# A decoder layer stack on one core: joined preparation of the attention, and later keys zeroed by GpSimd

## The chip, the core and the metric

The kernel runs on one NeuronCore of a Trainium2 chip. A core has a matrix engine (TensorE, PE in the profile), a vector engine (VectorE, DVE), an activation engine (ScalarE, ACT), a general engine (GpSimd, POOL) and an engine that only issues DMAs and waits (SyncE, SP). They run their own instruction streams and meet at semaphores. Matrix products land in PSUM, eight banks of 128 x 512 float32; everything else lies in SBUF. The metric is the device time of the whole program in microseconds (us).

## The reference, cut to what matters

The input is 2048 tokens of 128 channels. Four blocks follow, each adding to the stream: a causal attention, a feed-forward block with its own dense attention, a linear attention, and the same feed-forward block again.

```
def _L0_attn_a_ref(x, Wq, Wk, Wv, Wo):
    ...
    Q, K, V = (proj(Wq), proj(Wk), proj(Wv))
    attn = jnp.einsum('bhqd,bhkd->bhqk', Q, K) * SCALE
    causal = jnp.tril(jnp.ones((S, S), dtype=bool))
    attn = jnp.where(causal, attn, -jnp.inf)
    attn = jax.nn.softmax(attn, axis=-1)
    out = jnp.einsum('bhqk,bhkd->bhqd', attn, V)
    ...
def _L0_ffn_ref(x, ln1_g, ln1_b, Wqkv, bqkv, Wo, bo, ...):
    ...
    xn = _ln(x, ln1_g, ln1_b)
    qkv = xn @ Wqkv + bqkv
    ...
    attn = jax.nn.softmax(scores, axis=-1)
    ctx = jnp.einsum('bhqk,bkhd->bqhd', attn, v).reshape(b, s, d)
    x = x + ctx @ Wo + bo
    ...
x = x + _L0_attn_a_ref(_layernorm(x, axis=-1), ...)
x = x + _L0_ffn_ref(_layernorm(x, axis=-1), ...)
x = x + _L0_attn_b_ref(_layernorm(x, axis=-1), ...)
x = x + _L0_ffn_ref(_layernorm(x, axis=-1), ...)
```

There are 16 heads of 8 channels. The feed-forward block gets a normalised input and normalises it again, so its queries and keys come from a layer norm of a layer norm. After its attention come eight experts, of which each token takes one, and a shared one.

## The kernel before

The program is a row of closed blocks, with a barrier of all engines between them: setup, `prepare("a")`, `attention(True)`, `project_out`; `prepare("f")`, `attention(False)`, `project_out`, `experts`; `prepare("l")`, `linear_attention`, `project_out`; and the feed-forward sequence again. "Causal" below is the first attention, "dense" is that of the feed-forward block, which runs twice. Semaphores of a block that runs again are cleared ahead of it.

**Setup** loads the inputs with one DMA each (L187), makes constants on GpSimd, turns four weights on PE (L236) and zeroes a buffer in DRAM for the experts (L191). Everything after it waits for the first seven loads.

**Preparation** (L289 to L578) takes the tokens in four chunks of 512. It normalises (L259 to L282; twice over for "f"), turns each chunk so that channels lie on partitions (L437), and multiplies tokens by the weights in float32 (L451 queries and keys, L452 values). Each query and key value is then split into three bfloat16 parts whose sum is the float32 value: the first part (ACT, L495), what is left (GpSimd, L331), the second part (ACT, L499), the third (DVE, L390). Twelve DVE copies per chunk (L403) put the parts side by side in slots of 64 columns per head, so that one bfloat16 product over 64 rows gives an almost exact float32 score. PE turns the keys, a pair of heads at a time (L465, 128 per preparation), and ACT and DVE take them out of PSUM (L504, L410). The queries stay with tokens on partitions.

**Attention.** Queries come in 4 blocks of 512 tokens, heads in 4 quads; a block and a quad is a *group*, 16 groups in all. A group has one *step* per tile of 128 keys: 16 steps in the dense attention (256 in all), 4, 8, 12 or 16 in the causal one (160 in all). A step is four score products, one per head (PE, L600), four exponentials (ACT, L691), and four products with the values (PE, L616), which accumulate in bank 6. Scores pass through three PSUM banks; a bank is filled again once ACT has read it. The exponent needs the greatest score of each query, so every group is also gone through ahead of time in *units*: two heads, 128 queries, up to 512 keys (PE, L579), of which DVE takes the maximum (L643) from four further banks used in twos. Two units run beside each step. Before the first step lies a *prologue* that holds only units. When a group's units are done, DVE and GpSimd make minus the maximum in three bfloat16 parts (L650 to L668), which GpSimd writes into three columns of the query slots; the keys hold ones there. Queries are turned twice per group by PE (L635, 8 transposes) and taken out by ACT (L708): `qa` before the group's units and `qb`, with the maxima, two steps before its steps. At a group's end ACT keeps the sums (L697), PE turns them (L627), ACT takes them out (`ctx`, L705), DVE and GpSimd divide (L674, L682).

In the causal attention a step whose keys overlap the query block is *diagonal*: 64 of the 160 steps. Keys after the query get -1e30 added by two more products per head (L603), and likewise in the units (L582).

`attention_schedule` writes the order of units and jobs; each engine then walks the same list. `GAP` sets how many steps ahead the units lie.

## Time and profile before

| | us |
|---|---|
| Runs (three) | 2551.01, 2553.92, 2553.22; median 2553.22 |
| Profiled execution | 2556.06, its span 2554.3 |
| Setup | 0 to 36 |
| Preparation "a", causal prologue, causal steps | 36 to 95.3, to 114.9, to 555.4 |
| Preparation "f", dense prologue, dense steps (first) | 569.7 to 643.4, to 693.8, to 1349.5 |
| Experts (first) | 1363.2 to 1501.1 |
| Linear block | 1501.1 to 1612.0 |
| Preparation "f", dense prologue, dense steps (second) | 1612 to 1687.4, to 1738.1, to 2395.3 |

The times are those of the profiled execution, from the span's start. PE is busy 82% of the span, DVE 75%, ACT 66%, GpSimd 10%; in the dense steps PE reads 94%, but ends of its products are modelled, so its busy share there does not say that it sets the pace. The chain of waits on the page covers 6% of the span and does not name the loop.

### The profile page before, as it was taken

The page shows a single profiled execution, that of the slowest core. Times are in us where ns is not written, and L with a number is a line of the kernel's source. Part 1 is how long each engine was busy: PE and PEld are TensorE (multiplying, and loading weights), DVE is VectorE, ACT ScalarE, POOL GpSimd, SP SyncE. Part 2 cuts the span into 40 slices and gives each one's busy share as a digit, 9 for nine tenths or more (in the row PEclk, how much of TensorE's full clock was granted, in tenths as well). Part 3 has the DMA queues.
Part 4 walks back from the last instruction along what each step waited for, and adds up shares of the span by engine and source line. Part 5 has one row for each costly group of instructions (what it writes and reads, how often), then busy time and mean ns, then how long its engine had stood idle before and what let it go on. Part 6 is the DMA issues. An engine that isn't in the chain of part 4 may idle for free. (4 is left out here: it accounts for less than half of the span.)

```text
span 2554.3 us, 40906 instructions
## 1 busy us (share of the span) xinstructions
PE 2104.2 (82%) x15163; PEld 791.3 (31%) x15163; DVE 1918.0 (75%) x2557; ACT 1688.9 (66%) x3276; POOL 266.9 (10%) x445
## 2 busy tenths in 40 slices
PE   2688989974699999999987859448999999999687
PEld 1443323223122222222214744422222222222266
DVE  4678888817899999999934458789999999996233
ACT  1376868862188888888883433216888888888533
POOL 2100000003000000000002135210000000000122
PEclk9699999996599999999997989658999999999888
DMA  3000000000000000000001100000000000000111
GB/s 102 1 2 1 1 1 2 1 1 1 1 1 1 1 1 1 1 1 1 1 1 45 53 23 1 1 1 1 1 1 1 1 1 1 1 1 1 38 48 52
DMA packets 32045, 25.23 MB, mean 10 GB/s; under 512 B 4429, under 2 KB 28026, under 8 KB 31866
## 3 DMA queue, kind: packets, MB, share of 16 engines
q1 hardware_dynamic: 29818, 18.58, 2.5%
q0 software_dynamic: 2048, 4.20, 0.5%
q8 instruction: 120, 1.97, 0.3%
q14 instruction: 59, 0.48, 0.1%
HBM read 14.71 MB, written 7.86 MB: 9 GB/s over the span
## 5 line engine op out<-in xcount | busy, mean ns | idle before, releaser
L643 DVE TENSOR_REDUCE MX<-PS 128x2 f32<-128x1024 f32 (+2 forms) x1344 | 1531.9, 1182 | 175.7 <-PE PS L579 133.2
L691 ACT ACTIVATE AR<-PS 128x512 f32<-128x512 f32 (+2 forms) x2688 | 1355.3, 589 | 210.5 <-PE PS L600 174.9
L600 PE MATMUL PS<-AR,KT 64*128 64x512 bf16 (+2 forms) x2688 | 815.5, 378 | 113.8 <-ACT AR L708 49.5
L579 PE MATMUL PS<-KT,AR 64*128 64x512 bf16 (+3 forms) x2688 | 854.2, 395 | 66.9 <-DVE MX L643 60.4
L616 PE MATMUL PS<-AR,V 128*9 128x512 f32 (+3 forms) x5376 | 685.4, 582 | 0.2
L600 PEld LDWEIGHTS PS<-AR,KT 64*128 64x128 bf16 x2688 | 205.3, 94 | 856.4 <-ACT AR L691 669.7
L579 PEld LDWEIGHTS PS<-KT,AR 64*128 64x128 bf16 x2688 | 194.4, 94 | 278.0 <-DVE MX L643 263.3
L708 ACT COPY AR<-PS 128x1024 bf16<-128x1024 bf16 x96 | 97.3, 1014 | 152.0 <-PE PS L635 151.9
L674 DVE RECIPROCAL RC<-AR 128x16 f32<-128x16 f32 x48 | 11.8, 245 | 160.4 <-ACT AR L705 160.4
L616 PEld LDWEIGHTS PS<-AR,V 128*9 128x9 f32 x5376 | 79.8, 88 | 148.4 <-issue 129.8
L682 POOL TENSOR_TENSOR XH<-AR,RC 128x128 f32<-128x128 f32 x48 | 19.4, 405 | 952.9 <-DVE RC L674 943.0
L662 POOL CAST QT<-NM 128x16 bf16<-128x16 f32 x48 | 12.2, 254 | 897.6 <-DVE NM L650 897.6
L465 PE MATMUL PS<-IDB,AR 128*128 128x128 bf16 x384 | 38.7, 290 | 73.2 <-DVE AR L403 72.6
L1053 ACT ACTIVATE AR<-PS,AR 128x128 f32<-128x128 f32 x192 | 54.4, 372 | 41.6 <-PE PS L1108 41.6
L437 PE MATMUL PS<-IDF,XH 128*128 128x128 f32 x64 | 12.7, 354 | 83.5 <-DVE XH L268 83.5
L635 PEld LDWEIGHTS PS<-IDB,QT 128*128 128x128 bf16 x768 | 46.5, 102 | 77.2 <-ACT AR L691 66.9
L635 PE MATMUL PS<-IDB,QT 128*128 128x128 bf16 x768 | 63.5, 229 | 6.9 <-DVE PS L724 6.9
L504 ACT COPY KT<-PS 128x1024 bf16<-128x1024 bf16 x24 | 24.0, 1014 | 67.2 <-PE PS L465 67.2
L603 PE MATMUL PS<-MKQ,ID 64*128 64x128 bf16 x512 | 64.2, 220 | 0.0
L582 PE MATMUL PS<-MQK,ID 64*128 64x128 bf16 x512 | 59.9, 233 | 0.0
L465 PEld LDWEIGHTS PS<-IDB,AR 128*128 128x128 bf16 x384 | 35.6, 136 | 75.8 <-DVE AR L403 74.6
L1108 PE MATMUL PS<-AR 128*128 (+1 forms) x384 | 53.4, 284 | 6.4 <-DVE AR L989 4.2
(179 smaller groups left out, 1616.9 us busy)
## 6 DMA issues: line engine op xcount, KB each, us to landing
QT<-in_L_ffn_W_dram SPq DMA_DIRECT2D x2, 2048.0 KB, 8.3
AR<-slot_in_dram SPq DMA_DIRECT2D x12, 256.0 KB, 4.1
slot_out_dram<-AR SPq DMA_DIRECT2D x48, 64.0 KB, 1.6
W2S<-in_L_ffn_W_dram SPq DMA_DIRECT2D x8, 256.0 KB
slot_in_dram<-AR SPq DMA_DIRECT2D x1, 1536.0 KB, 8.7
out_dram<-X SPq DMA_DIRECT2D x1, 1024.0 KB, 5.1
AR<-in_L_ffn_rW_dram SPq DMA_DIRECT2D x2, 256.0 KB, 8.7
slot_in_dram<-XH,AR POOLq DMA_INDIRECT x32, 2.2
```

Of the source, the lines that this page charges most:

```text
L465: ins = pe.transpose(dst[:, P * j:P * j + P], KTOK[p][:, (i * PAIRS + j) * P:(i * PAIRS + j + 1) * P], IDB[:, :])
L579: ins = pe.matmul(dst, q, k, start=True, stop=not diagonal)
L582: ins = pe.matmul(dst[:, width - P:width], ID2[r, P * m:P * m + P], MQK2[r, P * m:P * m + P], start=False, stop=m == 1)
L600: ins = pe.matmul(dst[:, lo:CHUNK], k, q, start=True, stop=not diagonal)
L603: ins = pe.matmul(dst[:, lo:lo + P], ID2[r, P * m:P * m + P], MKQ2[r, P * m:P * m + P], start=False, stop=m == 1)
L616: ins = pe.matmul(ACC[32 * h:32 * h + E1, lo:CHUNK], v1_[:, kt, QUAD * g + h, :], pr[:, h, lo:CHUNK], start=kt == 0, stop=kt == keys[b] - 1)
L635: ins = pe.transpose(dst[:, j, P * t:P * t + P], QT[:, ((CT * b + t) * H + h) * SLOT:((CT * b + t) * H + h + 2) * SLOT], IDB[:, :])
L643: dve.tensor_reduce(mx_[:, i % 2, tt, 2 * pair:2 * pair + 2, part], src, AX.X, ALU.max).then_inc(s["max"], 1)
L691: act.activation(dst, SB[n % 3][:, lo:CHUNK], ACT.Exp, scale=SCALE).then_inc(s["drained"], 1)
L708: act.copy(dst, SB[n % 3].bitcast(BF16)).then_inc(s["drained"], 1)
L1053: ins = act.activation(HTS[i][:, P * f:P * f + P], HB[i][:, P * f:P * f + P], ACT.Gelu, bias=B1C[i][:, f:f + 1])
L1108: ins = pe.matmul(HB[i][:, P * f:P * f + P], W1C[i][:, P * f:P * f + P], XTS[:, bass.ds(j * P, P)], start=True, stop=True)
```

## The change

1. `prepare("a")` and `prepare("f")` are gone; their work is the first part of `attention`, in the same block, without a barrier between preparation and units. `prepare_linear` keeps the old code for the linear block.
2. Queries and keys are projected with channels on partitions (weights stationary, 512 tokens moving), split into three parts in that layout, and *spread* by PE: a constant 32-row selection matrix `SEL` times a part, three products accumulated, gives one pair of heads in its slot layout for 512 tokens. ACT takes the result out, and for keys adds the ones through a bias. There are 64 such jobs per attention (16 per chunk). A few run early; the others go out in duos, two jobs from different rows of the array in turn, through the three score banks: in the prologue, and in the causal attention one duo per step in its first 18 steps.
3. Queries now lie turned in `QT` for good, so `qa` and `qb` go. Minus the maxima are turned alone (4 transposes to 12 rows), taken out by ACT and put into the query rows by two DMAs from SP, 32 DMAs per attention. A group's first score product waits for them.
4. In diagonal steps the two products L603 go. Instead GpSimd zeroes later keys in the exponentials (`pool_mask`, 128 x 4 heads x 128, float32) before the product with the values. The units keep theirs.
5. The double layer norm of "f" is one: its second variance is computed from the first. The once-normalised stream `U`, needed later as the residual, is made by GpSimd during the prologue.
6. Setup is joined with the causal preparation: `x` comes in four loads, each waited for alone; DVE makes some constants; the zeroes for the experts lie in `QT`, which is therefore written only after their DMA. `GAP` is 4 instead of 5.

```diff
+        one = rest.pop(0)
+        two = next((j for j in rest if j[1] // 2 != one[1] // 2), rest[0])
+        rest.remove(two)
+        duos.append((one, two))
+    sched, sent = [], 0
     for st in range(begin, len(steps) + 5):
         e = {"units": [k for k in range(len(units)) if at[k] == st], "jobs": []}
+        share = (3 * (st - begin + 1) + 1) // 2 if st < 0 else sent + 1
+        while sent < min(share, len(duos)):
+            e["jobs"].append(("spread", sent))
+            sent += 1
         for i, (b, g) in enumerate(groups):
-            if st == turn[i]:
-                e["jobs"].append(("qa", i))
             if st == start[i] - 2:
-                e["jobs"].append(("qb", i))
+                e["jobs"].append(("rows", i))
             if st == start[i + 1] + 2:
                 e["jobs"].append(("ctx", i))
...
-                    for slot in range(6):
-                        for half, (dd, parts) in enumerate(((qd, Q_PARTS), (kd, K_PARTS))):
-                            a = A[p][parts[slot]][:, CHUNK * half:CHUNK * half + CHUNK].rearrange("p (n d) -> p n d", d=DH)
-                            ins = dve.tensor_copy(dd[:, :, DH * slot:DH * slot + DH], a)
-                    ins.then_inc(s["tok"], 1)
...
-                        for j in range(PAIRS):
-                            ins = pe.transpose(dst[:, P * j:P * j + P],
-                                               KTOK[p][:, (i * PAIRS + j) * P:(i * PAIRS + j + 1) * P], IDB[:, :])
-                        ins.then_inc(s["ktp"], 1)
...
+        def pe_project(pe, c):
+            pe.wait_ge(s["xt"], c + 1)
+            for w in range(2):
+                if c:
+                    pe.wait_ge(s["a0"], 2 * c + w - 1)
+                    pe.wait_ge(s["r1"], 2 * c + w - 1)
+                pe.matmul(bank(2 + w), W[:, D * (1 - w):D * (1 - w) + D], XT[c], start=True, stop=True).then_inc(s["qk"], 1)
+            for i in range(CT):
+                dst = bank(c % 2)[:, P * i:P * i + P]
+                if not causal:
+                    pe.matmul(dst, ONES[0:1, :], FBV[:, :], start=True, stop=False)
+                ins = pe.matmul(dst, XT[c][:, P * i:P * i + P], W[:, 2 * D:3 * D], start=causal, stop=True)
+            ins.then_inc(s["vp"], 1)
...
+        def pe_spread(pe, jobs):
+            bank_free(pe, place[jobs[-1]])
+            for w, pair, c in jobs:
+                pe.wait_ge(s["a1"], 2 * c + w + 1)
+                if w:
+                    pe.wait_ge(s["a2q"], c + 1)
+                else:
+                    pe.wait_ge(s["a2k"], c + 1)
+            for k in range(3):
+                for j in jobs:
+                    w, pair, c = j
+                    r = slice(32 * (pair // 2), 32 * (pair // 2) + 32)
+                    ins = pe.matmul(SB[place[j] % 3], sel_[r, w, k, pair % 2, :], PA[w][k][r, chunk(c)], start=k == 0, stop=k == 2)
+                    if k == 2:
+                        ins.then_inc(s["filled"], 1)
+
+        def act_spread(act, j):
+            w, pair, c = j
+            act.wait_ge(s["filled"], place[j] + 1)
+            if causal:
+                act.wait_ge(s_slots, 16)
+            dst, src = KQ[w][:, pair, chunk(c)], SB[place[j] % 3]
+            if w:
+                act.copy(dst, src).then_inc(s["drained"], 1)
+            else:
+                act.activation(dst, src, ACT.Identity, bias=KONE[:, 0:1]).then_inc(s["drained"], 1)
...
+            for i in range(TILES):
+                pool.tensor_scalar(U[:, i * P:(i + 1) * P], X[:, i * P:(i + 1) * P], MV[:, 2 * i:2 * i + 1], RSTD[:, i:i + 1],
+                                   ALU.subtract, ALU.mult).then_inc(s["u"], 1)
...
             if kt == 0 and h == 0:
-                pe.wait_ge(s["drained"], place["qb", i] + 1)
+                pe.wait_ge(s["rows"], 32 * (i + 1))
             r = half(h)
-            q = QB[i % 2][r, CHUNK * (h // 2) + lo:CHUNK * (h // 2) + CHUNK]
+            q = qt_[r, 2 * g + h // 2, CHUNK * b + lo:CHUNK * b + CHUNK]
             k = kt_[r, 2 * g + h // 2, P * kt:P * kt + P]
             dst = SB[n % 3]
-            diagonal = causal and kt >= CT * b
-            ins = pe.matmul(dst[:, lo:CHUNK], k, q, start=True, stop=not diagonal)
-            if diagonal:
-                for m in range(2):
-                    ins = pe.matmul(dst[:, lo:lo + P], ID2[r, P * m:P * m + P], MKQ2[r, P * m:P * m + P],
-                                    start=False, stop=m == 1)
-            ins.then_inc(s["filled"], 1)
+            pe.matmul(dst[:, lo:CHUNK], k, q, start=True, stop=True).then_inc(s["filled"], 1)
...
             pe.wait_ge(s["drained"], place["exp", st, QUAD - 1] + 1)
+            if st in masks:
+                pe.wait_ge(s["masked"], masks.index(st) + 1)
...
+        def pe_rows(pe, i):
+            n = place["rows", i]
+            pe.wait_ge(s["minus"], i + 1)
+            bank_free(pe, n)
+            dst = SB[n % 3].bitcast(BF16)
+            for t in range(CT):
+                ins = pe.transpose(dst[0:12, P * t:P * t + P], MP[:, 48 * (i % 2) + 12 * t:48 * (i % 2) + 12 * t + 12], IDB[:, :])
+            ins.then_inc(s["filled"], 1)
...
+            act.copy(MR[i % 2][0:12, :], SB[n % 3].bitcast(BF16)[0:12, 0:CHUNK]).then_inc(s["drained"], 1)
...
+            sp.wait_ge(s["drained"], place["rows", i] + 1)
+            for e in range(2):
+                row = SLOT * e + MROW
+                sp.dma_start(qt_[row:row + 3, 2 * g:2 * g + 2, chunk(b)], MR[i % 2][6 * e:6 * e + 6, :]).then_inc(s["rows"], 16)
...
-            else:
-                if kind == "qb":
-                    pe.wait_ge(s["minus"], i + 1)
-                dst = SB[n % 3].bitcast(BF16).rearrange("p (j t) -> p j t", t=CHUNK)
-                for j in range(2):
-                    h = QUAD * g + 2 * j
-                    for t in range(CT):
-                        ins = pe.transpose(dst[:, j, P * t:P * t + P],
-                                           QT[:, ((CT * b + t) * H + h) * SLOT:((CT * b + t) * H + h + 2) * SLOT], IDB[:, :])
...
+        def pool_mask(pool, st):
+            lo = lowest(st)
+            pool.wait_ge(s["drained"], place["exp", st, QUAD - 1] + 1)
+            seen = PR[st % RP].rearrange("p (h t) -> p h t", t=CHUNK)[:, :, lo:lo + P]
+            pool.affine_select(out=seen, in_=seen, compare_op=ALU.is_ge, fill=0.0, base=0, pattern=[[0, QUAD], [1, P]],
+                               channel_multiplier=-1).then_inc(s["masked"], 1)
...
+                dve_stats(dve, 0)
+                dve_stats(dve, 1)
+                dve_normalise(dve, 0)
+                dve_stats(dve, 2)
+                dve_normalise(dve, 1)
+                dve_left(dve, 0, 0)
+                dve_left(dve, 0, 1)
+                dve_stats(dve, 3)
+                dve_normalise(dve, 2)
+                dve_third_part(dve, 0)
+                dve_left(dve, 1, 0)
+                dve_left(dve, 1, 1)
+                dve_normalise(dve, 3)
+                dve_third_part(dve, 1)
+                for c in range(2, CHUNKS):
+                    dve_left(dve, c, 0)
+                    dve_left(dve, c, 1)
+                    dve_third_part(dve, c)
...
             @block.tensor
             def _(pe):
-                pe.wait_ge(s["zeros"], 1)
+                pe_turn(pe, 0)
+                pe_turn(pe, 1)
+                pe_project(pe, 0)
+                pe_turn(pe, 2)
+                pe_project(pe, 1)
+                pe_turn(pe, 3)
+                for c in range(CHUNKS):
+                    if c < len(early):
+                        for j in early[c]:
+                            pe_spread(pe, (j,))
+                    if c + 2 < CHUNKS:
+                        pe_project(pe, c + 2)
+                pe.wait_ge(s["vt"], CHUNKS)
+                pe.wait_ge(s["a0"], 2 * CHUNKS)
+                pe.wait_ge(s["r1"], 2 * CHUNKS)
                 for st, e in sched:
-                    for job in e["jobs"]:
-                        pe_job(pe, *job)
                     own = list(e["units"])
+                    for kind, i in e["jobs"]:
+                        if st < 0 and own:
+                            pe_unit(pe, own.pop(0))
+                        if kind == "spread":
+                            pe_spread(pe, duos[i])
+                        elif kind == "rows":
+                            pe_rows(pe, i)
```

The order of the instructions changes with it. First ACT in the dense steps, one group and a little more. Before, from the end of one group's `ctx`:

```order
L705 COPY AR<-PS 128x512
L691 ACTIVATE AR<-PS 128x512 x28
L708 COPY AR<-PS 128x1024
L691 ACTIVATE AR<-PS 128x512 x20
L708 COPY AR<-PS 128x1024
L691 ACTIVATE AR<-PS 128x512 x12
L697 COPY AR<-PS 128x512
```

and now (L755 are the exponentials, L679 takes the maxima out, L761 keeps the sums, L768 is `ctx`):

```order
L768 COPY AR<-PS 128x512
L755 ACTIVATE AR<-PS 128x512 x48
L679 COPY AR<-PS 12x512
L755 ACTIVATE AR<-PS 128x512 x12
L761 COPY AR<-PS 128x512
L755 ACTIVATE AR<-PS 128x512 x4
L768 COPY AR<-PS 128x512
```

Two copies of 1024 columns per group have become one of 12 rows by 512.

Second, PE in diagonal steps of the last query block. Before, steps of 384 and 256 queries:

```order
L600 MATMUL PS<-AR,KT 128x384
L603 MATMUL PS<-MKQ,ID 128x128 x2
L579 MATMUL PS<-KT,AR 128x512
L600 MATMUL PS<-AR,KT 128x384
L603 MATMUL PS<-MKQ,ID 128x128 x2
L579 MATMUL PS<-KT,AR 128x512
L600 MATMUL PS<-AR,KT 128x384
...
L616 MATMUL PS<-AR,V 9x512 x4
L635 MATMUL PS<-IDB,QT 128x128 x8
L600 MATMUL PS<-AR,KT 128x256
L603 MATMUL PS<-MKQ,ID 128x128 x2
L579 MATMUL PS<-KT,AR 128x128
L582 MATMUL PS<-MQK,ID 128x128 x2
```

and now (L648 scores, L628 units, L661 values, L671 the turned maxima):

```order
L648 MATMUL PS<-QT,KT 128x384
L628 MATMUL PS<-KT,QT 128x512
L648 MATMUL PS<-QT,KT 128x384
L628 MATMUL PS<-KT,QT 128x512
L661 MATMUL PS<-AR,V 9x512 x4
L671 MATMUL PS<-IDB,MP 12x128 x4
L648 MATMUL PS<-QT,KT 128x256
L628 MATMUL PS<-KT,QT 128x512
L648 MATMUL PS<-QT,KT 128x256
L628 MATMUL PS<-KT,QT 128x512
L648 MATMUL PS<-QT,KT 128x256
```

The L603 pairs are gone, eight transposes have become four, and the unit of 128 keys comes one step later, since `GAP` is smaller.

Third, PE in the causal preparation up to the first unit. Before:

```order
L452 MATMUL PS<-AW,AR 128x128
L451 MATMUL PS<-AW,AR 128x256
L452 MATMUL PS<-AW,AR 128x128
L451 MATMUL PS<-AW,AR 128x256
L452 MATMUL PS<-AW,AR 128x128
L465 MATMUL PS<-IDB,AR 128x128 x64
L308 UNCONDITIONAL_BRANCH
L744 UNCONDITIONAL_BRANCH
L635 MATMUL PS<-IDB,QT 128x128 x8
L579 MATMUL PS<-KT,AR 128x128
```

and now (L496 turns, L512 queries and keys, L517 values, L574 spreads):

```order
L496 MATMUL PS<-IDF,XH 128x128 x4
L574 MATMUL PS<-AR,SEL 128x512 x12
L512 MATMUL PS<-AR,AW 128x512 x2
L517 MATMUL PS<-AW,AR 128x128 x4
L512 MATMUL PS<-AR,AW 128x512 x2
L517 MATMUL PS<-AW,AR 128x128 x4
L628 MATMUL PS<-KT,QT 128x128
L631 MATMUL PS<-MQK,ID 128x128 x2
L628 MATMUL PS<-KT,QT 128x128
L631 MATMUL PS<-MQK,ID 128x128 x2
L574 MATMUL PS<-AR,SEL 128x512 x6
```

Of 128 transposes of keys (L465) none is left; 12 spread products precede the first unit and others stand between units.

## Rows read from the trace of the kernel before

**Rows 1.** Stretches: length, busy us (count) of PE, PEld, DVE, ACT, POOL; clock, DMA share, GB/s.
```profile
0.00:36.00 36.00, 1.34 (x5) 0.90 (x5) 2.64 (x2) 1.96 (x3) 6.07 (x65) 1.00 0.70 181
36.00:95.30 59.30, 29.58 (x208) 26.31 (x208) 42.52 (x120) 18.41 (x20) 15.83 (x9) 0.75 0.00 0
95.30:114.90 19.60, 14.07 (x149) 8.62 (x151) 13.98 (x21) 4.05 (x4) 1.75 (x7) 0.59 0.01 2
114.90:166.40 51.50, 44.39 (x561) 25.03 (x559) 36.80 (x45) 33.95 (x78) 4.09 (x15) 0.91 0.01 2
166.40:555.40 389.00, 345.73 (x3187) 120.05 (x3183) 281.49 (x287) 300.86 (x621) 16.38 (x57) 0.97 0.00 1
569.70:643.40 73.70, 29.58 (x208) 26.17 (x208) 56.93 (x192) 19.16 (x20) 25.18 (x14) 0.65 0.00 0
643.40:693.80 50.40, 28.60 (x109) 6.68 (x109) 47.31 (x44) 3.08 (x4) 1.01 (x4) 0.50 0.00 0
693.80:1349.50 655.70, 614.00 (x4295) 147.53 (x4295) 558.66 (x501) 570.13 (x1083) 21.27 (x75) 1.00 0.00 1
```

**Rows 2.** ACT in order of time, one group of dense steps (start, us, idle before)
```profile
861.10 2.07 ACT L691 ACTIVATE AR<-PS 128x512 f32<-128x512 f32 x4
863.74 0.59 ACT L705 COPY AR<-PS 128x512 f32<-128x512 f32 x1 [0.57 <-PE PS L627]
864.23 2.07 ACT L691 ACTIVATE AR<-PS 128x512 f32<-128x512 f32 x4
...
878.48 2.07 ACT L691 ACTIVATE AR<-PS 128x512 f32<-128x512 f32 x4 [0.31 <-PE PS L600]
881.08 1.01 ACT L708 COPY AR<-PS 128x1024 bf16<-128x1024 bf16 x1 [0.54 <-PE PS L635]
881.99 2.07 ACT L691 ACTIVATE AR<-PS 128x512 f32<-128x512 f32 x4
```

**Rows 3.** DVE in order of time, first score maxima of the causal and of the dense attention (start, us)
```profile
98.73 0.76 DVE L643 TENSOR_REDUCE MX<-PS 128x2 f32<-128x256 f32 x2 [2.75 <-PE PS L582]
...
646.94 36.35 DVE L643 TENSOR_REDUCE MX<-PS 128x2 f32<-128x1024 f32 x32 [2.85 <-PE PS L579]
```

**Rows 4.** ACT in order of time, diagonal steps of the causal attention
```profile
253.80 1.64 ACT L691 ACTIVATE AR<-PS 128x384 f32<-128x384 f32 x4 [0.47 <-PE PS L603]
...
257.27 1.28 ACT L691 ACTIVATE AR<-PS 128x256 f32<-128x256 f32 x4
259.20 0.67 ACT L691 ACTIVATE AR<-PS 128x128 f32<-128x128 f32 x3 [0.65 <-PE PS L603]
```

**Rows 5.** DVE in order of time, start of the preparation of the feed-forward block
```profile
569.71 1.65 DVE L259 BATCH_NORM_STATS2 ST<-X 128x6 f32<-128x128 f32 x8 [2.30 <-PEq L100]
571.39 0.64 DVE L262 BATCH_NORM_AGGREGATE MV<-ST 128x2 f32<-128x6 f32 x8
...
583.10 2.14 DVE L268 TENSOR_SCALAR XH<-U,MV,RSTD 128x128 f32<-128x128 f32 x8
```

**Rows 6.** POOL by line and form, whole span
```profile
L282 POOL TENSOR_TENSOR RSTD<-VE,MHALF 128x8 f32<-128x8 f32 x16 | 26.9, 1679 | 1.3
...
L335 POOL TENSOR_TENSOR U<-U,FB 128x2048 f32<-128x2048 f32 x2 | 10.9, 5473 | 0.0
...
L220 POOL TENSOR_SCALAR_AFFINE_SELECT MQK<-MQK 128x128 bf16<-128x128 bf16 x1 | 0.3, 292 | 0.2 <-issue 0.2
```

**Rows 7.** ACT by line and form, 560 to 700 us: busy us, mean ns, idle.
```profile
L486 ACT ACTIVATE AR<-PS,GB 128x512 f32<-128x512 f32 x4 | 3.0, 776 | 26.0 <-PE PS L437 26.0
```

**Rows 8.** PE in order of time, projection of a tile at full clock
```profile
48.39 0.60 PE L451 MATMUL PS<-AW,AR 128*128 128x256 f32 x2
...
49.04 0.60 PE L451 MATMUL PS<-AW,AR 128*128 128x256 f32 x2
```

**Rows 9.** DMA issues of the page: KB each, median us to landing
```profile
slot_in_dram<-AR SPq DMA_DIRECT2D x1, 1536.0 KB, 8.7
...
ID<-IDB SPq DMA_DIRECT2D x4, 16.0 KB, 2.5
```

631 lines of the change are left out of this document (350 added, 281 removed).

## The prediction

> **What bounds the kernel now.** I read the stretches of the span first [rows 1]: there the reader sees which stages run with every engine half idle. The first 114.9 us are setup (36 us), preparation (59.3 us) and prologue (19.6 us), and no engine is busy for more than 43 of the 59.3 us of preparation. The preparation of the dense attention takes 73.7 us, 57 of them DVE's, and its prologue 50.4 us, 47 of them DVE's. These are chains and barriers, so moving work between engines pays there. The dense steps take 655.7 us for 256 steps, 2.56 us each, with PE at full clock.
>
> Second, the order of time on ACT in the dense steps [rows 2]. The reader is to see the distance between starts of four exponentials: 2.38 us in a plain step (881.99 minus 878.48 is 3.51 with a `qa` copy between). Such a copy lasts 1.01 us and costs 1.13. A `ctx` step is 3.13 us long (864.23 minus 861.10), so its copy of 512 columns costs 0.75. DVE needs less: in the prologue 32 maxima follow each other in 36.35 us [rows 3], 1.136 each, 2.27 for the two of a step. So ACT sets the pace of the dense steps, and every copy on ACT adds its length.
>
> Third, the diagonal steps [rows 4]: 3.47 us for 384 queries with a `qb` copy, so 2.34 without it, and 1.93 for 256. The four exponentials of 256 columns are over in 1.28 us, and ACT then waits 0.65 us for the last product L603, where a plain step has 0.31 of this idle time [rows 2]. There PE's products decide, not ACT.
>
> **Preparation, dense.** Its maxima begin at 646.94, 77.2 us after its first instruction (569.71) [rows 3, 5]. For the new code I walk the chain. Four tiles of statistics are half of 1.65 + 0.64, 1.15 us, four tiles normalised half of 2.14, 1.07 [rows 5]. The power on GpSimd takes 1.68 us for 8 columns [rows 6]; for 4 it is bounded by 0.84 and 1.68, I take 1.2. First tiles are normalised at 4.3 us, the second chunk at 6.7. PE turns them (1 us at half clock), ACT takes 0.78 for it, being an activation with bias and scale [rows 7], and the first projection starts near 8 us. At full clock a tile costs 0.65 us for its 384 columns [rows 8], so the 4 x 384 columns of a chunk cost 2.6 us, and with the value bias as 4 more products of 128 columns 3.5; twice that at half clock (1.2 GHz), which is what this stretch reads for a third to a half of its time [rows 1] (clock 0.65). Per chunk ACT has two first parts, values, two second parts, one turn and two to four spread copies, 8 or so at 0.59 to 0.78 [rows 2, 7], 5.4 us. The projections of one chunk wait until the one before has left banks 2 and 3, which lies inside the same 5 to 7 us. Four chunks from 8 us on, with 10 early spreads of 3 x 0.22 us, end near 35 at full clock and 40 with the half-clock part. I take the first maximum at 38: 39 us saved. Bounds: 32 (ACT alone) and 56 (everything at half clock and nothing overlapped).
>
> **Dense prologue.** Before, 46.8 us from first maximum to first exponential (646.94 to 693.8). Now 40 units instead of 42, 40 x 1.136 = 45.4, and beside them 27 duos: 54 copies of 0.6 to 0.7 (between [rows 2] and [rows 7]) are 32 to 38 us of ACT, which idles today, and 27 x 3 x 0.22 = 18 us of PE if the two jobs of a duo overlap, 36 if not; both fit under the 45. Three banks for duos of two leave bubbles; I take 48, so 1 us lost. If that cover fails, each of 18 steps grows towards 3 us and it costs 12.
>
> **Dense steps.** 29 copies `qa` and `qb` lie in them (of 32; three are in the prologue), at 1.13: 33 us. Back come 15 copies of 12 x 512. By columns that is a `ctx` copy (0.59 us [rows 2]) at most, price 0.6 to 0.75, I take 0.7: 10.5. Saved: 22.5 us. Next in line is DVE: a group then takes 16 x 2.38 + 0.95 + 0.7 = 39.7 us on ACT against 32 x 1.136 + 0.5 = 36.9 on DVE, so ACT stays the bound and the saving is whole. One dense attention: 39 - 1 + 22.5 = 60.5 us, two: 121.
>
> **Setup and causal preparation.** Before, the first maximum is at 98.73 [rows 3]. Now DVE first writes constants. One of them, the zeroes, is its 2.64 us of today [rows 1]; with 2.8 thousand more columns beside its 3072 that is near 5.5 us, and DVE works on chunk 0 from 7 us. The first projection comes near 15. GpSimd has 15 small selection instructions (0.29 each by the select row [rows 6], 4.3 us) ahead of the power of chunk 2, so the second projection waits until 20. Four spreads end at 28, two more projections near 34. The zeroes for the experts, 1.5 MB, took 8.7 us to land [rows 9]. Issued near 16 they land near 25, ahead of the first spread copy at 26. First maximum at 37.5: 61 us saved, bounds 68 and 45.
>
> **Causal prologue and the 18 steps with duos.** Before 16.2 us from first maximum to first exponential. Now 12 duos pass there, 24 copies of 0.6 and their bubbles, 20 us: 4 lost. The first 16 steps took 51.5 us, 34 of it ACT's [rows 1], a third of it waits. They lose 7 copies (8 us) and get 32 of 0.6 to 0.7 and four rows copies, 24 us, with a bubble of some 0.4 per duo, since both results of a duo come out together. ACT alone then needs 53, with bubbles 60 to 63: 10 lost, bounds 0 and 15.
>
> **Causal steps 16 to 159.** 21 copies at 1.13 go, 12 at 0.7 come: 15.5 us saved.
>
> **Diagonal steps.** The 512 products L603 go. They make a score 0.34 us late per step (0.65 against 0.31 us of idle time [rows 2, 4]), 64 x 0.34 = 22 us to gain at most. In their place values wait for GpSimd. The row for a select of 128 is 0.29 us [rows 6], the lower end for one of 4 x 128. Four times that, 1.17, or 512 elements by the 2.67 ns of the 2048-wide addition (5.47 us), 1.4, are the upper end. I take 0.75, between the row and four times it. With two semaphores values then start some 0.95 us after the last exponential of their step; today they start one exponential later, 0.32 to 0.5 us. The delay of 0.5 us is partly hidden, because the next step's scores are already issued, and eats what the missing products give. I set the diagonal steps at no gain and no loss: 2.3, 1.9 and 1.7 us. With a mask of 0.3 us the 22 us are gained; with one of 1.4, 64 x 0.65 = 42 us are lost. GpSimd is otherwise idle (20 us of 440 [rows 1]) and its masks stand in the order of steps; `pool_minus`, queued among them, waits for DVE and may hold one mask per group for less than a step.
>
> One page speaks against GpSimd here: the Trainium skill, page GPSIMD Engine Reference, section on side-by-side cycle accounting, says that data-dependent branching costs some 12 cycles per element, and a tight one-input loop 1.8. At its 1.2 GHz the first would make a select of 128 last 1.28 us and one of 512 5.1 us; the row of 0.29 us for 128 does not bear that out. By the second, 512 take 0.77 us, and the sum would be the same as mine.
>
> **Rows by DMA.** From the copy by ACT two DMAs are to land before the next group. Copies between SBUF places landed after 2.5 us [rows 9]; with waits and two issues 3. Until the first score is needed ACT still has six exponentials, 3.6 us in the dense steps. It fits, by 0.6 us and the two banks still full. In diagonal steps the exponentials are shorter, but the last two steps take 3.6 us by the above.
>
> **Rest.** The barrier and the clearing of the preparation's semaphores ahead of the linear block go, 1.5 us. Experts and linear block stay. Sum: 61 - 4 - 10 + 15.5 + 121 + 1.5 = 185 us. The profiled execution took 2556.06, so 2371; it is 2.8 us above the median of the runs, so 2368.
>
> **The rivals.**
> - Slow preparation: the three new preparations run as chains at half clock, each 13 us longer than I have it. For it: today's clock there is 0.65 to 0.75 [rows 1]. Against: PE has more and denser work. 2407.
> - Quicker diagonals: the mask costs like the 0.29 us row and the early duos hide: 22 and 10 us more gained. 2336.
> - Masks late: 1.4 us each, by what the addition costs per element. Against it: that has two inputs, the mask one. 2410.
> - Rows late: the DMAs queue behind each other and each of 44 groups waits 1.2 us. For it: the 2.5 us of [rows 9] leave 0.6 us. 2421.
> - The change doesn't do what it says: duos do not run beside units, and the three prologues take ACT's and DVE's time in sequence, some 35 us more. 2403.
> - Slower than before: one mechanism, the masks. They are in series with values, and every us above 0.75 is paid 64 times. The gain is eaten when a mask takes 185/64 = 2.9 us more, 3.65 us, or 7.1 ns per element; nothing in the rows is above 2.7 for such work. If it took as long as the costliest GpSimd addition, 5.47 us [rows 6], 2368 + 64 x 4.7 = 2669. The page's rule on branching is of this kind.
>
> **How the numbers follow.** Forecast 0.42, quicker diagonals 0.18, slow preparation 0.15, masks late 0.11, rows late 0.07, duos in series 0.03, masks that eat the gain 0.03, no change 0.01. A measurement of this kernel tells 0.2% (5 us) from no change. All cases but the last two are faster: 0.96. The range reaches from 2328, a little beyond the quicker case, to 2414, beyond slow preparation and late masks.
>
> **What would show it.** The first maximum near 37.5 us, and 38 us after the first instruction of each dense attention; later than 50 means slow preparation. First exponentials 20 and 48 us after those. Dense groups of 39.7 us, with exponentials still 2.38 apart; a longer first step of a group, with PE waiting for a DMA, means late rows. A select on 512 elements of 0.6 to 0.9 us, and diagonal steps of about 2.3, 1.9 and 1.7 us. I am wrong if the dense steps do not get shorter by 20 us or more, or if the first 16 causal steps take over 70 us.

## The result, and the profile after

The changed kernel takes 2450.99 us (median of four runs, 2447.63 to 2454.75) against 2553.39 for the kernel before in the same comparison: ratio 0.9601, 95% interval 0.9584 to 0.9618. A second comparison later gave 0.9601 again (0.9583 to 0.9620). The forecast was 2368 with a range to 2414, so the change is a clear gain, but it brought 101 us between the two profiled executions (2556.06 to 2454.75) where 185 were forecast. The prediction was wrong by 83 us: it promised too much.

The stretches of the changed kernel, in the columns of [rows 1] (length, busy us and count of PE, PEld, DVE, ACT, POOL, granted clock, DMA share, GB/s):

```profile
0.00:39.80 39.80, 23.30 (x91) 13.41 (x93) 22.05 (x68) 17.74 (x31) 14.39 (x38) 0.91 0.58 158
39.80:68.70 28.90, 27.41 (x178) 8.51 (x174) 13.29 (x19) 15.59 (x27) 4.96 (x61) 0.52 0.01 2
68.70:136.40 67.70, 57.49 (x492) 20.39 (x490) 36.41 (x46) 44.00 (x105) 13.59 (x32) 0.88 0.01 2
...
526.00:583.00 57.00, 50.45 (x130) 24.41 (x132) 17.61 (x60) 21.30 (x34) 12.15 (x14) 0.56 0.00 0
583.00:649.60 66.60, 61.47 (x247) 11.90 (x249) 47.23 (x41) 31.97 (x56) 18.23 (x22) 0.50 0.00 1
649.60:1278.30 628.70, 605.31 (x4127) 137.16 (x4123) 558.36 (x503) 550.29 (x1069) 18.59 (x75) 1.00 0.01 1
```

Each row is a term of the prediction: first maximum of the causal attention, its prologue, its first 16 steps; then for the first dense attention preparation, prologue and steps. The reader is to look at the fourth and fifth row. For 123 us TensorE is busy 88 to 92% of the time. Its granted clock is 0.50 in the fifth row, the lower of its two levels (1.2 GHz), and 0.56 in the fourth, a mean over time at 0.50 and at 1.00 (2.4 GHz). VectorE and ScalarE idle beside it. Before, the same two stages had TensorE busy for 58 of 124 us [rows 1]. The bound has moved from chains and VectorE to a TensorE at half clock.

| stretch | before | after | forecast |
|---|---|---|---|
| causal, to the first maximum | 98.7 | 39.8 | 37.5 |
| causal prologue | 16.2 | 28.9 | 20 |
| causal steps 0 to 15 | 51.5 | 67.7 | 61.5 |
| causal steps 16 to 159 | 389.0 | 375.2 | 373.5 |
| dense preparation | 77.2 | 57.0 | 38 |
| dense prologue | 46.8 | 66.6 | 48 |
| dense steps | 655.7 | 628.7 | 633 |

The second dense attention reads 56.9, 66.7 and 628.4. Summed against before: 58.9 - 12.7 - 16.2 + 13.8 + 2 x (20.2 - 19.8 + 27.0) = 98.6 of the 101.3 us.

### The profile page after: what moved, and what is told of

It reads as the page before. It is cut to its first block and busy times, and to the rows that moved or that the text cites. A ratio compares the mean times of both kernels' runs of the same rounds, so it can differ in the third digit from the quotient of the medians.

```text
span 2452.7 us, 38178 instructions
## 1 busy us (share of the span) xinstructions
PE 2202.7 (90%) x14283; PEld 732.3 (30%) x14283; DVE 1813.5 (74%) x2235; ACT 1716.1 (70%) x3432; POOL 303.9 (12%) x559
## 5 line engine op out<-in xcount | busy, mean ns | idle before, releaser
L755 ACT ACTIVATE AR<-PS 128x512 f32<-128x512 f32 (+2 forms) x2688 | 1349.8, 588 | 207.9 <-PE PS L648 207.2
L628 PE MATMUL PS<-KT,QT 64*128 64x512 bf16 (+3 forms) x2688 | 860.8, 396 | 25.1 <-DVE MX L700 22.3
L648 PE MATMUL PS<-QT,KT 64*128 64x512 bf16 (+2 forms) x2688 | 812.8, 380 | 71.7 <-ACT AR L755 34.8
L661 PE MATMUL PS<-AR,V 128*9 128x512 f32 (+3 forms) x5376 | 692.0, 587 | 0.8 <-POOL AR L731 0.6
L648 PEld LDWEIGHTS PS<-QT,KT 64*128 64x128 bf16 x2688 | 204.8, 94 | 851.8 <-ACT AR L755 698.6
L628 PEld LDWEIGHTS PS<-KT,QT 64*128 64x128 bf16 x2688 | 190.2, 94 | 277.7 <-DVE MX L700 266.6
L574 PE MATMUL PS<-AR,SEL 32*128 32x512 bf16 x576 | 147.4, 579 | 9.1 <-ACT KT L587 5.9
L661 PEld LDWEIGHTS PS<-AR,V 128*9 128x9 f32 x5376 | 79.9, 88 | 154.5 <-issue 132.2
L587 ACT ACTIVATE KT<-PS,KONE 128x512 bf16<-128x512 f32 x96 | 62.5, 685 | 60.1 <-PE PS L574 60.1
L585 ACT CAST QT<-PS 128x512 bf16<-128x512 f32 x96 | 52.5, 587 | 49.3 <-PE PS L574 49.3
L574 PEld LDWEIGHTS PS<-AR,SEL 32*128 32x128 bf16 x576 | 32.7, 116 | 95.4 <-issue 40.5
L731 POOL TENSOR_SCALAR_AFFINE_SELECT AR<-AR 128x512 f32<-128x512 f32 x64 | 40.6, 634 | 149.5 <-ACT AR L755 149.5
L1155 DVE COPY AR<-QT 128x512 f32 x48 | 20.7, 431 | 48.1 <-PE PS L1274 46.8
L1274 PEld LDWEIGHTS PS<-AR 128*128 128x128 f32 x384 | 48.7, 200 | 11.3 <-issue 8.1
```

Of the source, the lines that this page charges most:

```text
L574: ins = pe.matmul(SB[place[j] % 3], sel_[r, w, k, pair % 2, :], PA[w][k][r, chunk(c)], start=k == 0, stop=k == 2)
L585: act.copy(dst, src).then_inc(s["drained"], 1)
L587: act.activation(dst, src, ACT.Identity, bias=KONE[:, 0:1]).then_inc(s["drained"], 1)
L628: ins = pe.matmul(dst, q, k, start=True, stop=not diagonal)
L648: pe.matmul(dst[:, lo:CHUNK], k, q, start=True, stop=True).then_inc(s["filled"], 1)
L661: ins = pe.matmul(ACC[32 * h:32 * h + E1, lo:CHUNK], v1_[:, kt, QUAD * g + h, :], pr[:, h, lo:CHUNK], start=kt == 0, stop=kt == keys[b] - 1)
```

## The experiments

Ratios are against the kernel before, with 95% intervals; the changed kernel has 0.9601 (0.9584 to 0.9618). Diffs are against the changed kernel unless said otherwise, and cut to what matters. The letters A to N name the theories that each expectation sets against each other; a "filler" is a product whose result is thrown away.

**Is it the clock? One filler a unit.**

```
+ def pe_fill(pe): pe.matmul(ACC, IDB[:, :], PA[0][0][:, 0:CHUNK], start=True, stop=True)
  if st < 0 and own: pe_unit(pe, own.pop(0))
+ if st < 0: pe_fill(pe)
```

> One product over all 128 rows and 512 columns (bf16, result overwritten later, in the bank of the sums that is free then) is added after each unit of the steps before step 0: 28 in each dense attention, 13 in the causal one. Theory A: the prologue is long because TensorE runs at its half clock there (granted 0.50 in the changed kernel, 66.6 us), and it runs so although it is busy 92% because its products use 32 and 64 rows only. Then the fuller products bring the clock up, the duos and units take half the time, and the dense prologue falls to what VectorE's 40 maxima of 1.22 us need, about 50 us: 2450 to 2455 less 2 x 16 and some 8 in the causal attention, 2395 to 2415. Rival B: the clock stays where it is whatever rows are used; then each filler costs 0.43 us of a TensorE that has no idle time to hide it, the dense prologue grows to about 77 us, the whole to about 2478. Rival C: the three banks and ScalarE's copies bound the prologue at either clock; then the clock rises in the records but the prologue stays within 3 us of 66.6.

Measured: 2473.95 us, 0.9668 (0.9644 to 0.9692). Its second row here is the filler itself, in the columns line, operation, shapes, count, busy us, mean ns, idle:

```profile
587.80:664.80 77.00, 75.31 (x276) 14.74 (x277) 47.87 (x41) 31.96 (x56) 18.47 (x22) 0.50 0.00 1
L667 PE MATMUL PS<-AR,IDB 128*128 128x512 bf16 x28 | 17.1, 609 | 0.0
```

Rival B's 77 us came out exactly, and its 2478 within 4 us. Theory A fell in this form: TensorE was busy for 75.3 of 77.0 us and still stood at 0.50. The Trainium skill (TensorE: Matmul & The Clock Gate, Part 1: The HAM clock gate) says that "the default state is throttled, and activity releases the throttle". Read as busy time in the profile, that does not fit this run, where 98% brought no rise; the measurement decides. That the 28 fillers cost 10.4 us (77.0 against 66.6), 0.37 us each, does show that TensorE's time bounds this stretch.

**The clock again, with a burst.** Twelve fillers ahead of the prologue and two after each unit. Their moving operand is now a constant, `SEL`, where the single filler had read a first part of the data; so three things differ from the run above: the burst, the number and the operand.

```
+ pe_fill(pe, 12)
  for st, e in sched:
...
+     if st < 0: pe_fill(pe, 2)
```

> The changed kernel with 12 products over 128 rows and 512 columns in a row ahead of the prologue, and two after each unit of the steps before step 0 (results overwritten). One filler a unit left the granted clock at 0.50 with TensorE busy for all 77.0 us of the dense prologue, and cost its 28 x 0.43 us. What is open: whether the clock can be had there at all. Theory A2: it rises where products over all 128 rows stand close together (in the changed kernel it rose for some 4 us behind the projections of 512 columns, and with the first products with values), so the burst raises it, and two fillers a unit hold it: a burst of up to 12 x 0.43 = 5 us, then a duo of 0.73, two units of 0.43 and fillers of 0.43 make 1.6 us a round, and VectorE's 48 us of maxima bound: 52 to 56 us in a dense prologue, 2425 to 2440 in all. Rival B: the clock stays at 0.50 or falls back at once: 28 x 0.86 + 5 = 29 us on 66.6 less the 5 that TensorE idles, 90 us, and some 14 in the causal prologue, 2505 to 2515.

Measured: 2424.43 us, 0.9491 (0.9476 to 0.9507), just under the lower end of what theory A2 gave. With more work in TensorE's queue the kernel is 27 us faster:

```profile
42.60:66.30 23.70, 22.44 (x203) 7.82 (x204) 13.26 (x18) 15.64 (x28) 2.45 (x27) 1.00 0.01 2
...
575.70:626.70 51.00, 47.92 (x298) 13.24 (x305) 46.25 (x41) 31.80 (x55) 14.15 (x17) 0.99 0.00 1
L574 PE MATMUL PS<-AR,SEL 32*128 32x512 bf16 x162 | 22.8, 377 | 0.0
```

The dense prologue falls from 66.6 to 51.0 us at a clock of 0.99 (2.4 GHz), a product of a duo from 620 to 377 ns, and VectorE is busy for 46.3 of the 51.0. So the clock cost this prologue at least 15.6 us, as the fillers' own time is still in the 51.0. With three fillers a unit, on top of the bias on VectorE (below), I had expected 59 to 62 us a prologue and 2405 to 2412 in all. The clock stood at 1.00, the prologue took 56.9 us with TensorE busy for 53.8, and the kernel 2407.90 (0.9427, 0.9406 to 0.9448), which its interval does not tell from the 2412.73 without fillers: there the fillers take back what the clock gives.

**The burst without the fillers.** The 12 products stay, those between units go.

> The changed kernel with the 12 products over 128 rows ahead of each prologue alone, and none between the units. With two more fillers a unit the clock stood at 0.99 through a prologue of 51.0 us and the kernel took 2424. Theory J: the burst raises the clock, but the duos and units alone do not hold it, as in the second dense attention of the run with the bias on VectorE, where it fell some 15 us in: dense prologues of 60 to 65 us with a mean clock of 0.6, the causal one near 22, 2440 to 2450. Rival K: once up, the clock stays up by itself, since at full clock VectorE bounds (48 us of maxima) and TensorE is busy for 80% of the time: prologues near 52 us, 2422 to 2430, and the fillers between units were of no use.

Measured: 2444.33 us, 0.9580 (0.9552 to 0.9608), no gain that the intervals tell from the changed kernel; the stretches decide:

```profile
578.60:635.20 56.60, 48.99 (x247) 11.02 (x245) 46.38 (x41) 31.83 (x56) 14.11 (x17) 0.70 0.00 1
...
1588.30:1649.40 61.10, 54.32 (x248) 11.38 (x249) 46.81 (x41) 31.80 (x55) 13.56 (x16) 0.61 0.00 1
```

The clock is raised and falls back under way, as theory J said: in slices of 5 us the first of these prologues reads 1.00 up to 600 us, 0.62 in the next slice and 0.50 from there on; the second falls near 1602. Duos and units behind three banks do not hold it.

**The kernel before with the same burst and fillers.** Why had 46.8 us held before, with TensorE at half clock as well?

> The kernel before with the same fillers as in the run with two a unit: 12 products over 128 rows ahead of each prologue and two behind each unit of the steps before step 0. Theory A: before, the dense prologue is bound by VectorE (47.3 of 50.4 us busy) though TensorE stands at half clock, being busy for 28.6 us only. The fillers may raise the clock, but the dense prologue stays within 2 us of 46.8 from first maximum to first exponential; the kernel gains at most 5 us and may lose the burst's 5 x 2: 2548 to 2565. Rival N: the clock was what held that prologue too; at full clock it falls to 42 us, 2535 to 2545.

Measured: 2566.42 us, 1.0054 (1.0038 to 1.0071). The first row is of the kernel before, the second of the experiment:

```profile
646.90:693.80 46.90, 26.95 (x99) 5.78 (x97) 46.83 (x43) 2.06 (x3) 1.01 (x4) 0.50 0.00 0
```
```profile
652.70:699.60 46.90, 39.47 (x185) 9.86 (x185) 46.87 (x43) 2.02 (x2) 1.01 (x4) 1.00 0.00 1
```

Twice the clock, the same 46.90 us: there VectorE's maxima filled the stretch, and half a clock cost nothing. Theory A's statement on the prologue held; the loss by the bursts was 13.7 us, just over its upper end of 12. The change put two and a half times as many products there (99 to 247) and brought TensorE from 27.0 us busy to 61.5, all at 0.50; the low clock that had cost nothing became the bound.

**A fourth bank.** The bank of the sums takes spread jobs before step 0.

```
- SB = [bank(4), bank(5), bank(7)]
+ SB = [bank(4), bank(5), bank(7), bank(6)]   # bank(6) for jobs of st < 0 alone
```

> The bank of the sums, free until step 0, serves as a fourth bank for the spread jobs of preparation and prologue; nothing else changes. Theory A (TensorE at half clock bounds): a duo of 1.46 us and two units of 0.6 us leave TensorE busy already, so a fourth bank gains what it idles: 5 us of the 66.6 in a dense prologue at most, 2 in the causal one, the whole 2440 to 2451. Rival C (three banks and ScalarE's copies bound): duos no longer wait for the copy of K's half, the 0.69 to 0.74 us a duo falls away, 27 x 0.5 to 0.7 in a dense prologue, so 50 to 54 us and 2415 to 2425 in all, at an unchanged clock of 0.50.

Measured: 2428.79 us, 0.9518 (0.9485 to 0.9550).

```profile
42.00:59.75 17.75, 15.60 (x180) 6.36 (x177) 12.96 (x19) 15.33 (x27) 5.08 (x61) 1.00 0.01 3
567.20:629.00 61.80, 60.18 (x247) 11.78 (x245) 47.18 (x41) 31.92 (x56) 18.23 (x22) 0.50 0.00 1
```

The dense prologue obeys theory A: it is 4.8 us shorter, of the 5.1 that TensorE had idled. In the changed kernel that idle time is to be seen round by round (start, us, engine, what, idle before and releaser):

```profile
600.21 0.61 PE L628 MATMUL PS<-KT,QT 64*128 64x512 bf16 x2
600.31 1.26 ACT L587 ACTIVATE KT<-PS,KONE 128x512 bf16<-128x512 f32 x2 [0.97 <-PE PS L574]
600.86 1.23 DVE L700 TENSOR_REDUCE MX<-PS 128x2 f32<-128x1024 f32 x1 [1.01 <-PE PS L628]
601.05 1.46 PE L574 MATMUL PS<-AR,SEL 32*128 32x512 bf16 x6 [0.23 <-ACT KT L587]
...
602.44 1.04 PE L628 MATMUL PS<-KT,QT 64*128 64x512 bf16 x4
```

A round lasts 2.23 us (602.44 - 600.21), 27 of them are 60 of the 66.6. TensorE waits 0.23 us in it for a bank; VectorE waits 1.01 for TensorE. The total, 22 us, was nearer to theory C, and for another reason: the causal prologue came to run at 1.00, 17.75 us instead of 28.9.

Why there and not in the dense prologue? The slices just ahead of the prologues show a pattern, though no run was made to test it. In both kernels the causal prologue is entered at 1.00 (36 to 39.8 us in the changed kernel, 40 to 42 with the fourth bank), and the dense ones of the run with the fourth bank at 0.50 or 0.51. With three banks a prologue entered at 1.00 fell back: within 3 us in the causal one of the changed kernel, after some 22 and 13 us in the two of the burst alone. With four banks it stayed at 1.00 for all of the 17.75 us here, and for the first 35 us of each dense prologue in the two kernels with bias and bank below. A prologue entered at 0.50 stayed at 0.50 with either number. So the bank did not raise the clock; it went with a clock that was kept.

**The two jobs of a duo one after the other.**

```
- pe_spread(pe, duos[i])
+ pe_spread(pe, duos[i][0:1]); pe_spread(pe, duos[i][1:2])
```

> The changed kernel with the two jobs of a duo issued one after the other, three products of 32 rows each, instead of in turns. Everything else stays, so this undoes one part of the joined preparation. Theory A: TensorE bounds the prologue at half clock, and the two jobs of a duo run in two row groups at once (six products took 1.46 us and not 2.6). In series a duo takes 2.6 us, the cycle of 2.24 us grows to some 3.4 to 3.8: 27 x 1.2 to 1.5 = 32 to 42 us in each dense prologue, 12 to 15 in the causal one, 10 in its first 16 steps, 2535 to 2560. Rival C (banks and ScalarE's copies bound): in series the first result is out 1.3 us earlier and its copy runs beside the second job, the cycle stays within 0.3 us of 2.24, and the kernel within 20 us of 2451.

Measured: 2446.73 us, 0.9587 (0.9562 to 0.9612), no change. Rival C's number, but not its reason:

```profile
576.50:640.80 64.30, 62.68 (x247) 14.61 (x249) 47.21 (x41) 32.09 (x56) 18.52 (x22) 0.50 0.00 1
...
600.08 1.56 PE L574 MATMUL PS<-AR,SEL 32*128 32x512 bf16 x6
```

Six products in 1.56 us, at 0.4 us from one start to the next within a job, cannot run one after another (2.6 us). Their records start at 600.078, 600.189, 600.479, 600.588, 600.906 and 601.014, and the two that raise the semaphore, the third of each job, are the last two. So the jobs ran in turns, though their products were issued three and three: the experiment did not undo what it was to undo, and says nothing on A against C. What the edit did do is let the first job go when one bank was free; the prologue is 2.3 us shorter, which that may explain.

**The dense preparation: the bias.** The values' bias moved to VectorE, or left out.

```
- pe.matmul(dst, ONES[0:1, :], FBV[:, :], start=True, stop=False)
- act.copy(dst, bank(c % 2)...)                # the copies stay where the bias is left out
+ dve.tensor_tensor(dst, bank(c % 2)..., bias, ALU.add)
```

> In the dense attentions the values' bias is added by VectorE as it moves them out of PSUM (one addition a chunk of 128 x 512), where the changed kernel has four products with the bias's row ahead of the four value products on TensorE and a copy by ScalarE. In the changed kernel the value phase takes 8 x 0.72 us a chunk at the granted clock of 0.50. Theory A (TensorE bounds the dense preparation of 57.0 us): 4 x 4 x 0.72 = 11.5 us go from each, 45.5 to 48 us, 2428 to 2432 in all. Rival G (the chain over VectorE and ScalarE bounds it): VectorE gets 4 x 0.7 us more and the products lay beside other work, so 55 to 60 us, 2447 to 2456.

Measured: 2412.73 us, 0.9441 (0.9424 to 0.9457), preparations of 42.9 and 43.7 us. More than theory A gave. Then the products alone were taken away:

> The changed kernel with the values' bias of the dense attentions left out: the 16 products of one row ahead of the value products go, ScalarE's copies stay as they are. Theory A (TensorE bounds the dense preparation; a value phase takes 8 x 0.72 us at half clock): the preparation falls from 57.0 to 45 us as with the bias on VectorE (42.9 and 43.7), 2424 to 2432. Rival M: what helped there was ScalarE's time, 4 copies of 0.6 us and their place ahead of the second parts in its queue; without the products alone the preparation takes 53 to 56 us, 2443 to 2449.

Measured: 2414.91 us, 0.9460 (0.9444 to 0.9476). First the lines of the changed kernel's preparation (526 to 583 us), then the same stretch of this run, where L572 is the line of the spreads:

```profile
L512 PE MATMUL PS<-AR,FW 128*128 128x512 f32 x16 | 14.6, 1068 | 0.0
L574 PE MATMUL PS<-AR,SEL 32*128 32x512 bf16 x32 | 13.9, 625 | 0.0
L517 PE MATMUL PS<-FW,AR 128*128 128x128 f32 x32 | 10.4, 417 | 0.0
L516 PE MATMUL PS<-FBV,ONES 1*128 1x128 f32 x32 | 10.2, 409 | 0.0
```
```profile
523.70:560.10 36.40, 26.23 (x98) 13.97 (x100) 17.44 (x61) 20.60 (x34) 10.61 (x14) 0.77 0.00 1
L512 PE MATMUL PS<-AR,FW 128*128 128x512 f32 x16 | 11.9, 887 | 0.0
L572 PE MATMUL PS<-AR,SEL 32*128 32x512 bf16 x32 | 7.5, 376 | 0.6 <-DVE AR L546 0.6
```

A product with one row (L516) costs 409 ns a pass, one with 128 rows (L517) 417, and each of the 16 is two passes: 10.2 us. Without them the preparation takes 36.4 and 38.7 us, not 57.0. The other 8 to 10 us came with the clock, 0.77 and 0.70 instead of 0.56: products that this edit did not touch got shorter, 1068 to 887 ns and 625 to 376. The preparation of the changed kernel itself moves between executions, though (52.5 to 57.0 us, see the last run); the medians give 36 us for both preparations, 18 each. Rival M is out. Of weight loads the Trainium skill (TensorE: Matmul & The Clock Gate, LDWEIGHTS (loading the stationary operand)) says that the columns decide their time, and not the rows; the trace agrees, with 245 ns a load for one row (L516) and 249 for 128 (L517), and shows the same of the products themselves.

**Masks.** Two runs: the products put back, and the masks left out altogether.

```
# the first run; the second only removes, and adds no products
- pool.affine_select(...)                      # and TensorE's wait for it
+ pe.matmul(dst[:, lo:lo + P], ID2[...], MKQ2[...], start=False, stop=m == 1)   # m in 0, 1
```

> The masks alone are put back as they were: two products of 128 columns into each diagonal score, and no masking by GpSimd, with the constants that this needs (four more small transfers). The joined preparation stays. My forecast had the two forms equal. Theory D: the mask on GpSimd is hidden (0.63 us each, 64 times, TensorE waited 0.6 us for all of them) and the products cost 8 x 0.06 us in a step that ScalarE bounds: within 3 us of the changed kernel's 2451. Rival E: the masks' products kept TensorE behind in the diagonal steps (2.54 and 1.93 before, 2.32 and 1.77 now), so putting them back costs 0.16 to 0.22 us x 64, 2461 to 2465. Rival F: the wait for GpSimd costs in the last diagonal steps (1.63 to 1.87 before, 1.93 to 1.98 now), so that the products are the quicker form, 2440 to 2446.

> The masks of GpSimd and TensorE's waits for them are left out, so later keys keep their weight in the diagonal blocks of the causal attention; all else is the changed kernel. With the products put back the kernel took 2454.8 against 2451, and the diagonal steps read 2.54, 1.89 and 2.11 us against 2.32, 1.77 and 1.98. Theory D: the masks are hidden, all 64 of 0.63 us: within 3 us of 2451, the second diagonal step (2.76 with the rows) at most 0.1 us shorter. Rival L: the values' wait for the mask holds the products behind it, and costs 0.15 to 0.3 us in the last three diagonal steps: 64 x 0.15 = 10 to 15 us, 2436 to 2441.

Measured: 2454.76 us, 0.9597 (0.9572 to 0.9621), and 2446.87, 0.9576 (0.9557 to 0.9596); both intervals overlap that of the changed kernel. The same group's last steps on ACT, in the changed kernel and then with the products put back:

```profile
203.31 1.64 ACT L755 ACTIVATE AR<-PS 128x384 f32<-128x384 f32 x4 [0.26 <-PE PS L648]
205.47 0.57 ACT L679 COPY AR<-PS 12x512 bf16<-12x512 bf16 x1 [0.52 <-PE PS L671]
205.95 1.16 ACT L755 ACTIVATE AR<-PS 128x256 f32<-128x256 f32 x4
207.72 0.66 ACT L755 ACTIVATE AR<-PS 128x128 f32<-128x128 f32 x3 [0.61 <-PE PS L648]
...
L731 POOL TENSOR_SCALAR_AFFINE_SELECT AR<-AR 128x512 f32<-128x512 f32 x64 | 40.6, 634 | 149.5 <-ACT AR L755 149.5
L661 PE MATMUL PS<-AR,V 128*9 128x512 f32 (+3 forms) x5376 | 692.0, 587 | 0.8 <-POOL AR L731 0.6
```
```profile
208.02 1.64 ACT L764 ACTIVATE AR<-PS 128x384 f32<-128x384 f32 x4 [0.48 <-PE PS L657]
...
210.71 1.24 ACT L764 ACTIVATE AR<-PS 128x256 f32<-128x256 f32 x4
212.60 0.67 ACT L764 ACTIVATE AR<-PS 128x128 f32<-128x128 f32 x3 [0.66 <-PE PS L657]
```

From 384 to 256 columns is 2.64 us with GpSimd's mask and 2.69 with products, from 256 to 128 it is 1.77 and 1.89. A mask takes 634 ns, and TensorE waited 0.6 us for all 64. Theory D gave 3 us to either side of 2451; the two runs lie 3.8 above and 4.1 below it, so both miss that band and both are nearer to it than to E or L. The causal steps took 443.7 us without masks and 442.9 with them, and between 437 and 445 over all runs. So a cost of the masks is not to be seen; one below those few microseconds can't be excluded.

**A better kernel.** Bias on VectorE and fourth bank together:

> Both edits that gained, together: the values' bias on VectorE, and the bank of the sums as a fourth bank in preparation and prologue. Alone they took 38 and 22 us off the changed kernel's 2451. Theory H: they work on different stretches (preparation 57.0 to 42.9 us, prologue 66.6 to 61.8, causal prologue 28.95 to 17.75), so the gains add up: 2388 to 2394; a little less if part of both gains was the second prologue's clock, a little more if a shorter preparation now enters both dense prologues at full clock. Rival I: both gained through the same moment, the clock at the start of the prologue, and overlap: 2398 to 2410.

Measured: 2384.17 us, 0.9343 (0.9288 to 0.9399), runs from 2370 to 2400.

```profile
522.70:562.50 39.80, 28.84 (x98) 15.46 (x100) 19.74 (x64) 18.67 (x30) 10.67 (x14) 0.74 0.00 1
562.50:607.60 45.10, 37.54 (x248) 10.24 (x249) 45.04 (x41) 31.43 (x57) 20.49 (x22) 0.95 0.00 1
```

The gains add up, as theory H said; the median is 4 us below its 2388 to 2394, which H allowed for if the prologues are entered at full clock. With runs this far apart the interval (2372 to 2401 us) is wide: it takes in all of H and the lower end of rival I. The profiled run, at 2375.47, shows what the faster ones look like: the prologue takes 45.10 us and VectorE is busy for 45.04 of them. That is the state that the forecast assumed. To make it less a matter of luck, 8 products over 128 rows go ahead of each prologue:

> The bias on VectorE, the fourth bank, and 8 products over 128 rows into a bank of the maxima ahead of each prologue. Bias and bank alone ran between 2370 and 2400, 2373.7 where the dense prologues read 0.95 and 45 us. Theory J: at full clock four banks let VectorE bound (it was busy for all of 570 to 600 us), and whether an execution starts its prologues at full clock decides between 2370 and 2400. The burst makes sure of it at 8 x 0.22 to 0.43 us each: 2372 to 2380, with a spread under 8 us. Rival K: the spread has another cause, and the burst only adds its own 3 x 2 to 3 us: a median of 2385 to 2392 and a spread as before.

Measured: 2378.99 us, 0.9313 (0.9298 to 0.9329), runs from 2374.7 to 2382.0, dense prologues of 44.8 us. As theory J gave, with a spread of 7 us instead of 30; this is the lowest median here, 7% under the kernel before. One filler a unit on top of it brought nothing:

> The bias on VectorE, the fourth bank, the 8 products ahead of each prologue, and one filler ahead of each unit of the first 16 (causal) and 40 (dense) in the unit's own bank. With the burst alone: 2379.0 (2374.7 to 2382.0), prologues of 44.8 us at 0.95. Theory A2: VectorE bounds there at full clock, the fillers fit into TensorE's gaps (busy 37 of 45 us, they need 40 x 0.22 = 8.8) and hold the clock at 1.00, and the time stays the same within 3 us, 2376 to 2382. Rival B: they stand ahead of the units in TensorE's queue, VectorE waits 0.22 us for each, 2392 to 2400.

Measured: 2383.28 us, 0.9339 (0.9324 to 0.9355). The clock is 1.00, but the prologue is 48.2 instead of 44.8 us, TensorE busy for 46.9 of it. A2 said 3 us more at most and it was 4.3; a part of B is true. Last, fillers in the gaps of the preparation, with the bias on VectorE but three banks, 4 fillers ahead of the prologue and 2 after each unit:

> The bias on VectorE, and products over 128 rows and 512 columns in the places of the dense preparation where TensorE waits (24 ahead of the first transposes, 4 after the second to fourth, one after each early spread), 4 ahead of the prologue and 2 after each unit of the steps before step 0. Theory A2: the dense preparation then runs at the full clock, its projections of 0.96 us take 0.86 and its value products 0.25 to 0.3, so that the chain over VectorE and ScalarE bounds it, 38 to 41 us instead of 42.9, and the prologue holds the clock, 50 to 54 us instead of 61 to 67: 2385 to 2400. Rival B: the clock cannot be held by fillers, and they delay what stands behind them: preparation 45 to 55, prologue 85 to 90, 2460 to 2490.

Measured: 2407.37 us, 0.9420 (0.9405 to 0.9436). The total lies between the two theories. The prologue is as A2 had it (51.2), the preparation as B had it, 50.4 and 48.0 us against 42.9 and 43.7 with the bias alone, though at 0.74 and 0.79: what the clock gives back there is less than the fillers take.

**The changed kernel once more.**

> The changed kernel itself, once more. All theories: 2451 within 4 us. Open is how far its stretches move between executions: the dense prologue should stay at 66.6 at a clock of 0.50; the dense preparation, which read 52.3 to 59.1 us in the runs that did not touch it, should lie in that range and be the shorter the higher its mean clock.

Measured: 2453.90 us, 0.9601 (0.9583 to 0.9620). Dense prologues 66.6 and 66.7 at 0.50; preparations 54.7 at 0.61 and 52.5 at 0.64, where the first profile had 57.0 at 0.56.

## Why the prediction was wrong

**Preparation, dense (38 against 57, twice: 38 us of the miss).** The step that failed is the price of the value bias. I went from 2.6 to 3.5 us a chunk for "4 more products of 128 columns", 0.22 us each at full clock, by scaling the 0.65 us of 384 columns [rows 8]. In the changed kernel such a product starts 0.42 us after the one ahead of it at full clock (first two lines: start, us) and 0.73 at half (last two):

```profile
536.83 0.49 PE L517 MATMUL PS<-FW,AR 128*128 128x128 f32 x2
537.25 0.48 PE L516 MATMUL PS<-FBV,ONES 1*128 1x128 f32 x2
...
548.71 0.80 PE L517 MATMUL PS<-FW,AR 128*128 128x128 f32 x2
549.44 0.79 PE L516 MATMUL PS<-FBV,ONES 1*128 1x128 f32 x2
```

So the bias was 10.2 us of products in four chunks where 3.6 were forecast, and 18 us or so of the preparation with the clock that goes with it. The clock itself I misread: a mean of 0.65 between 0.50 and 1.00 [rows 1] is half clock for 70% of the time, not for a third to a half. The rest of the chain was nearly right: without the bias it takes 36.4 and 38.7 us, where my sum has some 34. My upper bound of 56, everything at half clock and nothing overlapped, was nearly what happened.

**Dense prologue (48 against 66.6, twice: 37 us).** The step that failed is the cover. I wrote 27 x 3 x 0.22 = 18 us of TensorE under 45 of VectorE. 0.22 is the full clock's price, and [rows 1] had 0.50 in that very stretch. The sum also left out the units' own products, 28.6 us of TensorE in [rows 1]: twice 18 and those make 65, and measured are 61.5 us for duos and units at half clock, over VectorE's 47. At full clock both fit: TensorE is busy for 37.5 of 45.10 us with bias and bank changed. That two jobs of a duo overlap, that three banks leave small bubbles (4.8 us), and that VectorE's maxima are the floor (45.1 and 44.8 us at full clock with four banks) was right. The cost if the cover failed stood in the text with 12 us and had no chance of its own; it was 18.6 over the 48.

**Causal prologue (20 against 28.9: 9 us).** The same step. At 1.00 with four banks it takes 17.75 us.

**First 16 causal steps (61.5 against 67.7: 6 us).** ACT has 44.0 busy and 23.7 us idle, where I had 53 and some 8 (the terms that I named, 34 - 8 + 24, make 50). The term that was mis-sized is the bubble of 0.4 us a duo: ACT waits 22.6 us for spread products there. Of these 6.2 fall in one step, where ten units stand ahead of a duo; the order of before had a like wait, 7.3 us, so it was in the 51.5 already. The rest is 1.1 us for each of some 15 duos. Why the bubble is that long stays open, as no run took this term apart.

**Dense steps (22.5 forecast, 27.0 measured: 9 us the other way).** The mechanism was right, the rows copy too dear:

```profile
878.61 2.07 ACT L755 ACTIVATE AR<-PS 128x512 f32<-128x512 f32 x4 [0.31 <-PE PS L648]
880.87 0.57 ACT L679 COPY AR<-PS 12x512 bf16<-12x512 bf16 x1 [0.19 <-PE PS L671]
881.35 2.01 ACT L755 ACTIVATE AR<-PS 128x512 f32<-128x512 f32 x4
883.71 2.07 ACT L755 ACTIVATE AR<-PS 128x512 f32<-128x512 f32 x4 [0.35 <-PE PS L648]
```

The step with it is 2.74 us long, the plain one 2.37. Part of its 0.57 us lies in the 0.31 that ACT idles anyway, so it costs 0.37 and not 0.7. A group takes 39.3 us (39.7 forecast).

**Setup and causal preparation (37.5 against 39.8), steps 16 to 159 (15.5 against 13.8), diagonals (nothing against nothing, mask 0.75 against 0.634 us), rows by DMA.** These held; for the DMAs with the rows TensorE's weight loads waited 1.1 us in the whole kernel. The rivals on masks and late rows did not come. "Slow preparation" had the half clock right and the mechanism wrong: not chains, but a full TensorE. That its 39 us are close to the preparations' 19, 19 and 2 is luck. "Duos do not run beside units" was near in size too, 35 us in three prologues against 46, but the duos did run beside units; what filled was TensorE, which that rival does not name.

The signs that I gave for being wrong were the dense steps and the first 16 causal steps. Neither showed it (27.0 us gained, 67.7 us long): I had looked for trouble on ACT, and it was on TensorE, in the stages where I had called the cover safe.

## What to carry to other kernels

When work is moved onto an engine in a stretch where its clock reads half, price it at that clock, and add what that engine already does there: a stage bounded by another engine hides the half clock until the change fills the half-clocked one. Small products are not small: at the same 128 columns one with a single row cost what one with 128 rows cost, and scaling down from wide products gave half the price. Where TensorE stands at half clock with products of few rows, full ones can be worth more than the work they add, if the clock is then kept: 12 ahead of the prologue with two after each unit gained 27 us, the 12 alone nothing that could be told. A fourth bank gained 22 us.

## What the runs showed of the hardware

- TensorE stood at a granted clock of 0.50 for 77.0 us while it was busy for 75.3 of them, with products over 32, 64 and (28 of 276) 128 rows. With 12 products over 128 rows ahead and two instead of one between units, of a constant operand, it stood at 0.99. Which of these differences did it is not settled.
- Prologues entered at 1.00 fell to 0.50 after 2 to 22 us with three banks, and with four stayed at 1.00 for 35 us; those entered at 0.50 without fillers stayed there (read from the prologues named under "A fourth bank"; no run tests it).
- Products of two jobs in different row groups, issued three and three, ran in turns, in nearly every duo of the dense prologue. The Trainium skill (TensorE: Matmul & The Clock Gate, Part 3: Packing small matmuls — row/col tiling) has products start and end in the order of the program; here a product of the second job started at 600.189 us, ahead of the first job's second at 600.479. The trace differs, and it decides.
- GpSimd's select on 4 x 128 columns of float32 takes 634 ns, little over twice the 292 ns of one of 128 in bfloat16 [rows 6].
